# Value products of two head groups in one bank, and the first groups' maxima in rows of their query stacks

## What was changed

The values of two groups (a pair) are now summed into one bank: V's columns are laid out with a stride of 18, zeros between the heads, so that a head of the even group writes columns 0 to 8 of its 32 output rows and one of the odd group columns 9 to 17. One copy to OG, one pair of transposes and one division serve both; the division is written in two halves, and the turn of the attention's output waits for each half alone. The bank is held from the even group's product to the odd one's; the program now assigns the two banks W by which is free, no longer in strict turn. P holds 10 heads instead of 8.

For groups 0 and 1, the turned maxima are written into two free rows of each half of PQ (rows 32, 33 and 96, 97), against which PK has the value -1, so the score product takes the maximum off and the picking product is gone. For that the split maxima go to a wider tile HLP, four transposes are made instead of two, and ScalarE copies twice. The parts' blocks in the stacks are moved to leave these rows free. `max_pick` is gone; the products that keep TensorE busy in waits multiply `ones` instead. The list of steps is in another order.

```diff
-P_HEADS = 8
+PAIRS = GROUPS // 2
+V_STRIDE = 2 * (HD + 1)
+P_HEADS = 10
-PICKED_LEN_ROW = 48
+PICKED_LEN_ROW = 56
+PICKED_MAX_ROW = 32
+PICKED_Q_BLOCKS = ((0, 1, 2), (3, 6), (5,))
+PICKED_K_BLOCKS = ((1, 3, 5), (0, 6), (2,))
...
-a5e3/1 a5e3/2 a5v2 a5e3/3 a5r2 a5v3 a5r3 o5t o5
+a5e3/2 a5e3/3 a5v2 a5v3 a5r1 o5t o5
...
+        def free_bank():
+            banks = [b for b in range(WIDE_BANKS) if b not in open_banks.values()]
+            assert banks, name
+            return min(banks, key=lambda b: -1 if last_use[b] is None else last_use[b])
...
-        V = [sb(f"V{i}", [128, TT, V_COLS + PV_ROWS]) for i in range(K_SETS)]
+        V = [sb(f"V{i}", [128, TT, V_FIRST + (HEADS - 1) * V_STRIDE + PV_ROWS]) for i in range(K_SETS)]
+        HLP = sb("HLP", [128, PICKED_GROUPS, 2, TT, 128], bf16)
...
+        def max_rows(o):
+            return slice(64 * o + PICKED_MAX_ROW, 64 * o + PICKED_MAX_ROW + MAX_ROWS)
...  TensorE
-                        pe.matmul(SA[0][:, :], identb[:, :], max_pick[:, :, :].rearrange("p j c -> p (j c)"),
+                        pe.matmul(SA[0][:, :], ones[:, :], ones[:, :].unsqueeze(1).to_broadcast([128, 4, 128]),
...  exps
-                    late = g < PICKED_GROUPS
-                    if not late and j == 0:
+                    if g >= PICKED_GROUPS and j == 0:
                         pe.wait_ge(max_stacked[g], 16 * (int(st.attn[1]) + 1))
+                    elif j == 0:
+                        pe.wait_ge(sem["neg_turned"], by[f"{st.attn}n{g}"].end["neg_turned"])
...
-                    if j == 0:
-                        pe.wait_ge(sem["neg_turned"], by[f"{st.attn}n{g}"].end["neg_turned"])
...
-                        last = pe.matmul(bank[:, :].rearrange("p (k q) -> p k q", k=QT), max_pick[:, j, :],
-                                         MT[:, g, :].unsqueeze(1).to_broadcast([128, QT, SEQ]),
-                                         start=False, stop=True, skip_group_check=True)
...  negatives
-                    for t in range(TT):
-                        last = pe.transpose(bank[:, t * 128:(t + 1) * 128], HL[:, st.g, t, :], identb[:, :])
+                    parts = HLP[:, st.g, :, :, :].rearrange("p a t c -> p (a t) c") if st.g < PICKED_GROUPS \
+                        else HL[:, st.g - PICKED_GROUPS, :, :]
+                    for i in range(parts.shape[1]):
+                        last = pe.transpose(bank[:, i * 128:(i + 1) * 128], parts[:, i, :], identb[:, :])
...  values
-                    bank = wide(st.w)
+                    if g % 2 == 0:
+                        wait_freed(st.freed_by)
+                        bank = W[st.bank]
+                    else:
+                        bank = W[bank_at[st.w]]
...
-                            at = (GROUP * g + j) * (HD + 1)
+                            at = (GROUP * g + j) * V_STRIDE + (0 if g % 2 else V_FIRST)
...
-                                             start=(kt == 0), stop=(kt == QT - 1), skip_group_check=True)
-                    last.then_inc(wide_full, 1)
+                                             start=(kt == 0 and g % 2 == 0), stop=(kt == QT - 1 and g % 2 == 1),
+                                             skip_group_check=True)
+                    if g % 2:
+                        last.then_inc(wide_full, 1)
...  ScalarE
-                    act.activation(MT[:, st.g, :], bank[:, 0:T], ACT.Copy).then_inc(sem["neg_turned"], 1)
+                    if st.g < PICKED_GROUPS:
+                        for o in range(2):
+                            act.activation(PQ[max_rows(o), 2 * st.g:2 * st.g + 2, o, :],
+                                           bank[max_rows(o), 0:2 * T].rearrange("p (a t) -> p a t", a=2), ACT.Copy) \
+                               .then_inc(sem["neg_turned"], 1)
+                        return
+                    act.activation(MT[:, st.g - PICKED_GROUPS, :], bank[:, 0:T], ACT.Copy) \
+                       .then_inc(sem["neg_turned"], 1)
...  VectorE
-                    dve.tensor_copy(PK[K_SET[st.attn]][:, 2 * st.g:2 * st.g + 2, :].rearrange("p a t -> p (a t)"),
-                                    wide(st.w)[:, :]).then_inc(sem["k_picked"], 1)
+                    dve.tensor_scalar(PK[K_SET[st.attn]][:, 2 * st.g:2 * st.g + 2, :].rearrange("p a t -> p (a t)"),
+                                      wide(st.w)[:, :], minus_rows[:, :], None, ALU.add).then_inc(sem["k_picked"], 1)
...
-                    dve.tensor_copy(OG[:, st.g, :], wide(st.w)[:, 0:T]).then_inc(sem["out_copied"], 1)
+                    if st.g % 2:
+                        dve.tensor_copy(OG[:, st.g // 2, :], wide(st.w)[:, 0:T]).then_inc(sem["out_copied"], 1)
...  out_rows
-                    link(dve.reciprocal(RC[:, :, :], w[:, :, :, HD]))
+                    link(dve.reciprocal(RC[:, :, :, :], w[:, :, :, HD:2 * (HD + 1):HD + 1]))
...
-                    dst = OT[0][:, :, GROUP * HD * g:GROUP * HD * (g + 1)].rearrange("p t (j d) -> p t j d", d=HD)
-                    dve.tensor_tensor(dst, w[:, :, :, 0:HD],
-                                      RC[:, :, :].unsqueeze(3).to_broadcast([128, TT, GROUP, HD]), ALU.mult) \
-                       .then_inc(sem["out_scaled"], 1)
+                    for t in range(TT):
+                        dst = OT[0][:, t, 2 * GROUP * HD * g:2 * GROUP * HD * (g + 1)] \
+                            .rearrange("p (q j d) -> p j q d", q=2, d=HD)
+                        out_part = w[:, t, :, 0:V_STRIDE].rearrange("p j (q m) -> p j q m", q=2)[:, :, :, 0:HD]
+                        dve.tensor_tensor(dst, out_part, RC[:, t, :, :].unsqueeze(3).to_broadcast([128, GROUP, 2, HD]),
+                                          ALU.mult).then_inc(sem["out_scaled"], 1)
```

More of the change, by code:

```diff
@@ L186, in uses @@
         return {"neg_parts": 1}, []
+    if kind == "negatives" and p["g"] < PICKED_GROUPS:
+        return {"neg_turned": 2}, [("neg_turned", 2)]
     if kind == "negatives":
@@ L190, in uses @@
         return {"prob": 1}, []
+    if kind == "values" and p["g"] % 2 == 0:
+        return {}, []
     if kind == "values":
@@ L294, in attention @@
             before = [*before, "mb"]
-        for g in range(GROUPS + 4):
+        for g in range(2 * PAIRS + 4):
             for k in range(GROUP):
@@ L317, in attention @@
                     add("negatives", f"{n}n{e}", [f"{n}s{e}"] + [f"{n}n{e - 1}"] * (e >= 1), attn=n, g=e, mask=mask)
[L318 to L321, removed]
+            pair = (g - 5) // 2
+            if g % 2 and 0 <= pair < PAIRS:
+                needs = [f"{n}v{2 * pair + 1}"] + ([f"{n}r{pair - 1}"] if pair else list(rows) + [f"{n}z"] * lengths)
+                if (n, pair) == ("a0", 0):
                     needs.append("mn")
-                add("out_rows", f"{n}r{e}", needs, attn=n, g=e, mask=mask, lengths=lengths)
+                add("out_rows", f"{n}r{pair}", needs, attn=n, g=pair, mask=mask, lengths=lengths)
             e = g - 3
             if 0 <= e < GROUPS:
-                needs = [f"{n}e{e}/{GROUP - 1}", f"{n}w"] + [f"{n}r{e - 1}"] * (e >= 1) + [f"{n}v{e - 1}"] * (e >= 1)
+                needs = [f"{n}e{e}/{GROUP - 1}", f"{n}w"] + [f"{n}v{e - 1}"] * (e >= 1)
                 add("values", f"{n}v{e}", needs, attn=n, g=e, mask=mask)
@@ L477, in __init__ @@
         self.kind, self.s, self.name, self.base, self.end, self.own, self.w = kind, s, name, base, end, own, w
+        self.bank, self.freed_by = None, None
         self.src, self.dst, self.after, self.then, self.kv = (p.get(n) for n in ("src", "dst", "after", "then", "kv"))
@@ L505 @@
[L505 to L509, removed]
@@ new lines @@
+a0n2 a0m3/2 a0m3/3 room2 a0e1/1 a0e1/2 a0v0 a0s3 a0n3 a0e1/3 room3 a0e2/0 a0e2/1 mn a0e2/2 cc a0v1 a0e2/3 a1k a0e3/0
+a0e3/1 a0r0 a0v2 a0e3/2 a0e3/3 a0v3 a0r1 a1ks0 p0 o0t n12s o0 n0s n0 a1w h1 a1ks1 a1q a1ql a1qs0 a1qs1 a1m0/0 a1m0/1
+a1m0/2 a1m0/3 a1m1/0 a1m1/1 a3w a1m1/2 a1s0 a1n0 f0 a1m1/3 a1e0/0 a1s1 a1m2/0 a1e0/1 a1m2/1 a1e0/2 a1m2/2 a1n1
+a1m2/3 a1e1/0 a1m3/0 a1e0/3 a1s2 a1m3/1 a1m3/2 a1m3/3 a1n2 a1e1/1 a1s3 a1e1/2 a1e1/3 a1v0 a1n3 a1e2/0 a1e2/1 a1v1
+a1e2/2 a3k a1e2/3 a1e3/0 a1e3/1 a1e3/2 a1e3/3 a1r0 a1v2 a1v3 a1r1 o1t o1 n12 n1s n1 f1 h2 ff0u ff0 k3 n2s n2 x1 f2
@@ new lines @@
+m0 a2q a2ql a2k a2l a2qs0 a2ks0 a2ks1 a2qs1 a2m0/0 a2m0/1 a2w a2m0/2 a2m0/3 a2m1/0 a2m1/1 e0 a2m1/2 a2m1/3 a2z a2s0
+a2n0 a2e0/0 a2m2/0 a2m2/1 a2m2/2 a2e0/1 a2m2/3 a2s1 a2s2 lek a2e0/2 a2n1 a2m3/0 a2m3/1 a2e0/3 a2e1/0 a2m3/2 a2n2
+a2m3/3 a2v0 a2e1/1 a2e1/2 a2e1/3 a2s3 a2n3 a2e2/0 leq a2v1 a2e2/1 a2e2/2 a2e2/3 a2e3/0 a2e3/1 a2e3/2 a2e3/3 a2r0
+a2v2 a2v3 a2r1 z0 n3s n3 lekv y1 nz a3q m1 a3ql f3 a3x a3l a3qs0 a3ks0 leo a3m0/0 a3m0/1 p6 a3qs1 a3m0/2 a3ks1
+a3m0/3 a3y a3m1/0 a3s0 a3m1/1 let a3n0 a3m1/2 a3m1/3 le a3m2/0 a3s1 n6s n6 a3e0/0 a3m2/1 a3m2/2 a3m2/3 a3s2 a3e0/1
@@ new lines @@
+a3e0/2 a3m3/0 a3e0/3 a3n1 a3z a3m3/1 a3m3/2 a3e1/0 a3m3/3 a3n2 a3s3 a3e1/1 a3v0 f6 a3e1/2 a3e1/3 a3n3 a3e2/0 a3e2/1
```

(105 more changed lines are left out.)

60 lines of the change are left out of this document (23 added, 37 removed).

## The computation

```python
def attention(q_in, kv_in, mask):              # a0..a5, 256 queries, 256 keys, 16 heads, dh = 8
    q, k, v = heads(q_in @ Wq), heads(kv_in @ Wk), heads(kv_in @ Wv)
    scores = einsum('bhqd,bhkd->bhqk', q, k)   # masked / causal / cut by length / plain
    attn = softmax(scores / sqrt(8), axis=-1)
    return einsum('bhqk,bhkd->bhqd', attn, v)
```

## The kernel as it stood

| | us |
|---|---|
| time, median of 3 runs | 283.68 (283.05 to 285.36) |
| profiled execution, own time | 284.47 |
| its span on the slowest core | 282.8 (cores 278.6 to 282.8) |
| granted TensorE clock, mean of that core | 0.970 of full speed |
| PE busy | 236.8 (84%) |
| PEld busy | 151.8 (54%) |
| DVE busy | 171.1 (61%) |
| ACT busy | 121.7 (43%) |
| POOL busy | 47.9 (17%) |

### Profiler output for the unedited kernel

One profiled execution on the slowest core, in us unless ns is written; L12 is line 12 of the kernel. 1 busy time (PEld: TensorE's weight loads), 2 busy tenths in 40 slices (PEclk: granted clock), 3 DMA queues, 4 the chain that ended last, 5 costly groups with the idle time before them and its releaser, 6 DMA issues.

```text
span 282.8 us, 5231 instructions; the slowest of 8 cores (278.6 to 282.8 us)
## 1 busy us (share of the span) xinstructions
PE 236.8 (84%) x1785; PEld 151.8 (54%) x1785; DVE 171.1 (61%) x601; ACT 121.7 (43%) x256; POOL 47.9 (17%) x123
## 2 busy tenths in 40 slices
PE   4979959799797998586996878858798779899996
PEld 1535534455473786263544555435554344469995
DVE  6599446983447965689856475455954595443111
ACT  4425742366144465123671212014483338555552
POOL 7701110220142110301203502121110121010000
PEclk9999997999999999979999799797999999999999
DMA  6140595500011320014000000001500000000000
GB/s 155 32 112 25 165 283 183 171 6 1 2 28 28 104 79 1 0 33 148 3 24 5 2 0 1 2 0 32 163 13 0 17 14 1 2 0 2 0 2 19
DMA packets 10225, 13.15 MB, mean 47 GB/s; under 512 B 1120, under 2 KB 7384, under 8 KB 10072
## 3 DMA queue, kind: packets, MB, share of 16 engines
q1 hardware_dynamic: 10056, 12.79, 15.7%
q10 hardware_dynamic: 144, 0.04, 0.1%
HBM read 10.27 MB, written 0.13 MB: 37 GB/s over the span
## 4 chain that ended last, share of the span: by engine, by line
PE 40%; DVE 22%; issue 21%; DMA 4%; POOL 4%; SPq 3%; ACT 3%; DVEq 0%; POOLq 0%
DVE NEG L1957 6%; PE ST L1198 5%; PE W L1321 5%; DVE HB L1953 5%; PE SA L911 4%; PE W L1011 4%; PE W L1150 4%; DMA FC2B<-in_fc_bias 3%; SPq L773 3%; PE ST L1095 2%; POOL RS L1588 2%; PE SA L1067 2%; PE W L979 1%; DVE R L1788 1%; PE W L1159 1%
## 5 line engine op out<-in xcount | busy, mean ns | idle before, releaser
L1446 ACT ACTIVATE P<-ST 128x512 f32<-128x512 f32 (+1 forms) x96 | 52.0, 583 | 23.5 <-PE ST L1113 13.4
L911 PE MATMUL SA<-max_pick,identb 128*128 128x512 bf16 x112 | 31.1, 413 | 0.0
L1957 DVE TENSOR_REDUCE NEG<-SA 128x2 f32<-128x512 f32 x48 | 29.3, 679 | 0.5 <-PE SA L1067 0.4
L1588 POOL TENSOR_TENSOR RS<-MV,minus_half 128x2 f32<-128x2 f32 x15 | 10.6, 706 | 99.8 <-DVE MV L1779 99.8
L1150 PE MATMUL W<-P,V 128*32 128x256 f32 (+1 forms) x384 | 24.9, 376 | 1.3 <-ACT P L1446 1.2
L1953 DVE CUSTOM_DVE_ANT_0 HB<-SA,mask_q 128x256 f32<-128x256 f32 x64 | 22.6, 421 | 0.0
L1067 PE MATMUL SA<-PK,PQ 128*128 128x256 bf16 (+1 forms) x96 | 16.2, 269 | 6.9 <-DVE NEG L1957 2.8
L1424 ACT ACTIVATE PQ<-W,ones_row 64x512 bf16<-64x512 f32 x20 | 13.6, 682 | 18.2 <-PE W L1011 18.0
L1962 DVE COPY OG<-W 128x256 f32<-128x256 f32 x24 | 10.2, 424 | 18.2 <-PE W L1150 18.0
L1516 ACT ACTIVATE HB<-ST,COL 128x256 f32<-128x256 f32 x32 | 15.1, 475 | 12.6 <-PE ST L1198 11.7
L1321 PEld LDWEIGHTS W<-EXPERT,HB 128*128 128x128 f32 x120 | 18.0, 191 | 1.4
(11 more groups left out here) (293 smaller groups left out, 453.8 us busy)
## 6 DMA issues: line engine op xcount, KB each, us to landing
EXPERT<-in_expert_mats SPq DMA_DIRECT2D x8, 512.0 KB, 4.7
ROW<-in_rows SPq DMA_DIRECT2D x1, 1796.0 KB
SQ<-Q SPq DMA_DIRECT2D x36, 32.0 KB
MAT<-in_mats SPq DMA_DIRECT2D x2, 512.0 KB, 11.8
MAT<-in_mats SPq DMA_DIRECT2D x1, 768.0 KB, 12.8
MAT<-in_mats SPq DMA_DIRECT2D x1, 704.0 KB, 5.6
SK<-K SPq DMA_DIRECT2D x18, 32.0 KB
MAT<-in_mats SPq DMA_DIRECT2D x1, 516.0 KB, 14.9
```

Source lines behind the costliest of these rows:

```text
L911: pe.matmul(SA[0][:, :], identb[:, :], max_pick[:, :, :].rearrange("p j c -> p (j c)"), start=True, stop=True)
L1446: act.activation(P[:, *probs(st.g, st.k, 0, used)], ST[n % EXP_BANKS][:, 0:used], ACT.Exp, scale=ATTN_SCALE).then_inc(sem["prob"], 1)
L1588: pool.tensor_tensor(RS[s][:, :], MV[s][:, :, 1], minus_half[:, :], ALU.pow) \
L1957: ins = dve.tensor_reduce(dst, tile, AX.X, ALU.max)
```

## Expected

VectorE was taken to limit the first, third and fourth attention. Gains of 3.5 and 4.5 us, less roughly 2 us of later start and 1.3 us of bank holding, net 4.7: 283.7 to 279.0 us, range 273.5 to 284.0.

## Timing with the edit

New time over old: 1.0076, so slower.

| | before | after |
|---|---|---|
| median of 20 runs each, us | 284.15 (281.96 to 285.97) | 286.46 (284.6 to 289.56) |
| ratio | 1 | 1.0076, 95% interval 1.0051 to 1.0101 |
| profiled execution, us; its cores' spans | 284.47; 278.6 to 282.8 | 285.03; 281.4 to 283.3 |

The change costs 2.3 us. The two profiled spans differ less (282.8 and 283.3 us), because the profile takes the slowest core, and core 3 of the kernel before was 1.7 us behind the next one; all eight cores of after lie at 281.4 us or above. The granted clock is no cause: the dies' medians are 0.973 and 0.979 before, 0.976 and 0.973 after.

A forecast was written before the change was run, and what follows sets the result against it.

The forecast's parts named there:

- The step that failed: First, third, fourth attention: two copies and two small chains go, 3.5 us in all; other three: tail sheds 2.2 us each.
- two steps of copy and transposes: Tail behind the maxima in three attentions: two value copies with transposes and TensorE's wait go, 1.1 us each, 2.2 us.
- the held bank: Pair's bank in the attentions: being held longer was to cost about 1.3 us.
- The charge for the copies: Groups 0 and 1: wider ScalarE copies add 9.4 us; first exponential 0.7 us later in each attention.
- some ScalarE time: Three attentions not limited by VectorE: ScalarE time given back, unsized, leaving about 1.5 us gain each.
- the gapless run: Last attention: VectorE's maxima run 9.75 us without a gap, hiding most of the picking products' TensorE cost.
- The size of the added work: Twelve picked groups: two ScalarE copies instead of one add 0.79 us a group, 9.4 us in all.
- 15.2 us at most: All attentions: TensorE time removed with 40 picking products of 379 ns and the causal ones.
- The stronger rival: While exponentials run, ScalarE limits: 9.4 us added, 5 us of copies back, 288 us; slower by over 1%: 0.12.

## Review

### Why the prediction was wrong

It forecast 279.0 us, a gain of 1.7%; the kernel took 286.46 us against 284.15, a loss of 0.8%.

**The main cause of the loss.** In groups 0 and 1 of each attention the turned maxima now go through two ScalarE copies of 2 partitions x 512 columns, 1.20 us together, where one of 128 x 256 took 0.38 us. The score product, the first thing that needs them, waits for both, and TensorE was idle there for 11.9 us in all. With the picking products gone but the one narrow copy kept, the kernel took 278.9 us (ratio 0.980 to the kernel before) and this wait was 3.2 us; the way through the two wide copies, with its two more transposes per group, added 7.8 us to that, of the 9.8 us (twelve times 0.82) by which the copies are longer. With one of the two copies left out, and all the rest of the change in place, the kernel took 280.36 us.

**The step that failed** is what the prediction booked for the pairs, the summing of two groups into one bank. Its terms for them were 3.5 us in the three attentions where it took VectorE to set the pace, and 2.2 us in each of the other three, where the tail behind the maxima was to shed two steps of copy and transposes; less 1.3 us for the held bank that makes 3.5 + 6.6 - 1.3 = 8.8 us. With the pairs and the new list alone the kernel took 280.51 us, ratio 0.988: a gain of 3.5 us, give or take 1.2. And the steps that were dropped did not give even this. In the profiled executions the six attentions, from the first maximum to the last division, took 130.1 us before and 130.8 us with the pairs alone (medians of the eight cores). In the three where 6.6 us were to go, 61.7 us became 61.8. What got shorter are the stretches ahead of the attentions, 111.6 to 108.9 us, and 1.9 us of that lie before the first maximum of the kernel, where no pair has yet been summed.

Two things had been read wrongly. That VectorE limits the fourth attention was taken from a window that ends at its last maximum. The value copies come behind that: of the 24 in the kernel before, all but one (in the third attention) stand behind the last maximum of their attention. There VectorE waited for TensorE's value products, 18.2 us in all ahead of the 24 copies and 22.6 us ahead of the 12 that are left, so the 5.1 us saved went into waiting. And in the tail the last step, the one that nothing covers, stays and is longer: from the end of the last exponential to the end of the last division the six attentions took 16.7 us before, 18.3 with pairs.

**The charge for the copies** was less wrong. The prediction let the first exponential of an attention start 0.7 us later, in three of them, and gave back "some ScalarE time" besides, 0.7 us each if its 1.5 us are to come out of 2.2 + 0.7 - 0.7; for the other three it took 2 us. That is 6.2 us of the 9.4 us of copies; 7.8 us were measured, give or take 2. Its account of where they are paid was incomplete. The stretches from the first copy to the first exponential grew from 7.5 to 11.3 us, as it had it, though by 3.8 us in six and not 0.7 in each. But group 1's copies are waited for as well (0.56 us of idle TensorE in the last attention), and a wait in TensorE's queue holds back what stands behind it: in the last attention the score products of the next maxima came late, and VectorE, which had run 9.75 us without a gap, stopped for 0.76 us. Ahead of all maxima VectorE's idle time grew from 0.7 to 8.0 us. The prediction had used the gapless run to show that the picking products were hidden, and did not ask what would break it. The queues' rule is in the Trainium skill, PSUM — Partial Sum Buffer, section "Engine vs sequencer instructions": matmuls start and complete in program order. By that rule a late operand delays every later product; the trace agrees, with 1.17 us of idle TensorE followed by the 0.76 us of VectorE.

**What the prediction had right.** The size of the added work: it put it at 0.79 us a group; measured are 0.82. And that the picking products were nearly free: it gave them 0.7 us in each of three attentions, 2.1 us. Leaving them out gained 2.2 us, which is not clear of noise but agrees. They had been 40 of 379 ns, 15.2 us, and 16 short causal ones, 4.0 us more, so its "15.2 us at most" was too low.

The stronger rival, that ScalarE limits, the whole 9.4 us come in and only 5 us come back, gave 288 us and came nearer than the forecast, with 7.8 us in and 5.7 us back measured. Its reason was not the one found: ahead of the exponentials ScalarE still stood idle for 15.3 us in all, 11.9 us of it waiting for TensorE's score products.

**The sum of the miss.** 286.46 - 279.0 = 7.5 us are 8.8 - 3.5 = 5.3 us of pairs and list, 7.8 - 6.2 = 1.6 us of copies, and 0.5 us by which the kernel before measured slower in 20 runs (284.15 us) than in the first three (283.68); the rest is rounding.

**What it left out** is the list of steps. The changed kernel in the list of the kernel before took 291.99 us (ratio 1.029), and the pairs alone in it 288.9 us (1.010, against 0.988 in the new list). So beside the pairs the new list is worth about 2%, and the copies alone cost more than the kernel's net loss shows. Part of where it gains can be read: with the pairs alone the first maximum comes 13.0 us after the start in the new list and 15.0 us in the old, and the first maximum of the second attention 9.5 and 12.2 us after the last division of the first. There a transfer of bias rows held TensorE for up to 3.6 us in the old list. The block between the fourth and the fifth attention went the other way, 45.8 us in the old list and 47.2 in the new, with both parts of the change. It stays open which moves of the list count, and what the list would do without the pairs.

### What to carry to other kernels

- When a new piece is put on an idle engine, look at where it stands in the chain. Here TensorE's busy time fell by 12.4 us and 11.9 us of waiting for ScalarE's copies came in. A piece that every later step of an in-order queue waits for is paid at most of its length, also on an engine that is 43% busy.
- Before a dropped step is booked as a gain, look at what its engine did just before it. The twelve copies that went had been waited for: 5.1 us of VectorE's work went, and 4.4 us of its waiting came. Take the window of a stage over its whole length, too: here one that left out the tail made VectorE look like the limit.
- A run without a gap on one engine shows what is hidden under it only as long as that engine is fed; ask which queue feeds it, and what new wait stands in that queue.
- When a change comes with a new order of the steps, time the parts in one and the same order: in the old list both the pairs and the whole took 2% longer than in the new.

### What was not expected of the hardware

A ScalarE copy of 2 partitions x 512 columns took 588 ns, nearly as long as an exponential of 128 partitions x 512, and longer than a copy of 128 x 256 (0.38 us): here the columns set the time, not the partitions. The exponentials of after, with that shape alone:

```profile
L1486 ACT ACTIVATE P<-ST 128x512 f32<-128x512 f32 x80 | 43.4, 605 | 12.5 <-PE ST L1142 11.9
```

The page ScalarE: Activation LUTs of the Trainium skill, section "What ACT_TABLE_LOAD costs", has 186 ns + 0.833 ns a column for an activation of 128 partitions with immediate operands, an estimate of 613 and 399 ns for the two; the trace has 588 and 384. Two such copies out of one bank took 1.20 us together, with no overlap, while two exponentials in a row took 1.09 us in the kernel before.
